# A side's remainder taken from the PSUM bank, rows rounded by VectorE, and the output bias added by TensorE

### What is the reference?

```python
x = _ln(rotated) * (1.0 + scale) + shift
q = (x @ Wq + bq)   # 16 heads of 16; k and v alike
scores = einsum('bhqd,bhkd->bhqk', q / sqrt(16), k) + attention_bias
probs = softmax(where(src_mask, -inf, scores))
ctx = einsum('bhqk,bhkd->bhqd', probs, v).reshape(B, S, D)
x = x + (ctx @ Wo + bo)
h = _ln(x) * g2 + beta2
return x + gelu(h @ W1 + b1) @ W2 + b2
```

### Which lines change?

A side's first part is cast by ScalarE directly from the bank, with the bias added; VectorE then takes the first remainder from the bank in one instruction (bank plus bias minus the first part), so that GpSimd only takes the second remainder. VectorE, not ScalarE, rounds the transposed rows of the next batches. The output bias becomes a product of a row of ones and a row of the bias on TensorE that starts the bank of each output projection, and GpSimd's additions of it to all rows go. The head whose mask TensorE adds is the second of four instead of the fourth, and the slots of the sides, of v, of the transposed rows and of the second output projection are moved.

```diff
@@ -68,31 +68,31 @@
 C_ID, C_FREQ, C_TURN, C_PHASE, C_ALL = 0, P, P + 1, P + 1 + 24, P + 1 + 48
 
-TURN_AT = [[13, 16], [11, 19], [11, 19]]
-SIDE_AT = [22, 27, 32, 37]
+TURN_AT = [[13, 17], [11, 20], [11, 20]]
+SIDE_AT = [23, 30, 38, 42]
 SIDES = [0, 2, 1, 3]
-V_AT = [25, 30]
+V_AT = [27, 34]
 NFULL = 3
 STATS_ORDER = [0, 2, 3, 1]
 COS_ORDER = [0, 2, 3, 1]
 NV = NT // 2
 
-OUT_AT = [5, 13]
+OUT_AT = [5, 14]
 
 
 ACT_LAG, DVE_LAG = 3, 4
 PV_AT, COPY_AT, CTX_TURN_AT, DENOM_AT, DIVIDE_AT = 4, 6, 7, 10, 10
 V_COPY_AT = 9
-HIGH_AT, LOW_AT, SIDE_BIAS_AT, V_BIAS_AT = 1, 1, 1, 1
-CAST_AT, REST_AT, CAST2_AT, REST2_AT = 2, 4, 5, 8
+HIGH_AT, LOW_AT, V_BIAS_AT = 1, 2, 2
+CAST_AT, REST_AT, CAST2_AT, REST2_AT = 1, 3, 5, 12
 RESIDUAL_AT = 5
 AGGREGATE_AT = 24
 HAT_AT, SCALE_AT, SHIFT_AT = [3, 4, 5, 6], 2, 3
-HAT2_AT, SCALE2_AT, SHIFT2_AT, ROW_AT = [44, 45, 46, 47], 13, 14, 16
+HAT2_AT, SCALE2_AT, SHIFT2_AT = [44, 45, 46, 47], 13, 14
 STORE_AT, STACK_AT, STACK2_AT = [14, 17], 17, [7, 11]
 
-ON_PE = 3
+ON_PE = 1
 W1_LOADS = [12, 13]
 FIRST_ON_PE = 2
 DVE_COPIES = [1, 4, 6]
@@ -135,7 +135,7 @@
         bank_ctx_t = bank_c[:, HALF:2 * HALF]
 
-        qk_full = sb("qk_full", [P, NFULL, S])
+        qk_rest = sb("qk_rest", [P, NFULL, S])
         xT_low = sb("xT_low", [P, NC, S], F32R)
         X = sb("X", [P, TILES, D])
         ctx_raw = sb("ctx_raw", [P, 2, HALF])
@@ -148,7 +148,7 @@
         w_o = sb("w_o", [P, NC, D])
         b_qk = sb("b_qk", [P, 4])
         bv_row = sb("bv_row", [P, D])
-        bo_row = sb("bo_row", [P, D])
+        bo_row = sb("bo_row", [1, D])
         b1_col = sb("b1_col", [P, NF])
         g2_col = sb("g2_col", [P, NC])
         beta2_col = sb("beta2_col", [P, NC])
...
...
@@ -348,7 +346,7 @@
         def pool_masks(b, u):
 
             blk, j, q = unit(u)
-            return b * POOL_MASKS + 3 * blk + j + 1 - 3 * FIRST_ON_PE
+            return b * POOL_MASKS + 3 * blk + j + 1 - (j > ON_PE) - 3 * FIRST_ON_PE
 
         def by_dve(u):
             return u % 8 in DVE_COPIES
@@ -427,17 +425,11 @@
                 eng.dma_start(term_rows[m, :, lo:hi + 1:step, :],
                               parts[:, part, m:m + 1, :].broadcast_to([P, n, S])).then_inc(stored[i], 16)
 
-        def first_rest(eng, s, m):
-
-            full = qk_full[:, s % NFULL, :]
-            eng.wait_ge(cast1, s + 1)
-            eng.tensor_tensor(full, full, parts[:, 0, m, :], ALU.subtract).then_inc(rest1, 1)
-
         def second_rest(eng, s, m):
 
-            eng.wait_ge(rest1, s + 1)
+            eng.wait_ge(qk_out, s + 1)
             eng.wait_ge(cast2, s + 1)
-            eng.tensor_tensor(parts[:, 2, m, :], qk_full[:, s % NFULL, :], parts[:, 1, m, :], ALU.subtract).then_inc(rest2, 1)
+            eng.tensor_tensor(parts[:, 2, m, :], qk_rest[:, s % NFULL, :], parts[:, 1, m, :], ALU.subtract).then_inc(rest2, 1)
 
         @block.sync
@@ -487,7 +479,7 @@
             stack(sp, 0, 1, first=True)
             store_parts(sp, 0, 1)
             sp.dma_start(w_o[:, :, :], wo.rearrange("(c p) n -> p c n", p=P)).then_inc(rows_in, 16)
-            sp.dma_start(bo_row[:, :], bo.rearrange("(o n) -> o n", o=1).broadcast_to([P, D])).then_inc(rows_in, 16)
+            sp.dma_start(bo_row[:, :], bo.rearrange("(o n) -> o n", o=1)).then_inc(rows_in, 16)
             sp.dma_start(b1_col[:, :], b1).then_inc(rows_in, 16)
             sp.dma_start(g2_col[:, :], g2).then_inc(rows_in, 16)
             sp.dma_start(beta2_col[:, :], beta2).then_inc(rows_in, 16)
@@ -560,13 +552,6 @@
                 pool.wait_ge(scaled_x, b)
                 dst = X[:, NT * b:NT * b + NT, :]
                 pool.tensor_tensor(dst, dst, row_scale(b)[:, :, D:2 * D].broadcast_to([P, NT, D]), ALU.add).then_inc(shifted_x, 1)
-
-            def add_bo(b):
-
-                pool.wait_ge(x_turned, NC * b + NC)
-                dst = X[:, NT * b:NT * b + NT, :]
-                pool.tensor_tensor(dst, dst, bo_row[:, :].rearrange("p (o d) -> p o d", o=1).broadcast_to([P, NT, D]), ALU.add)\
-                    .then_inc(wo_bias, 1)
 
             def turn_sine(b, i):
 
@@ -617,17 +602,10 @@
                         scale_x(b + 2)
                     if b + 2 < B and c == SHIFT2_AT:
                         shift_x(b + 2)
-                    if not last and c == ROW_AT:
-                        if b == 0:
-                            pool.wait_ge(rows_in, 16 * 5)
-                            add_bo(0)
-                        add_bo(b + 1)
                     for n, at in enumerate(SIDE_AT):
                         if not last:
                             if c == (at + REST2_AT) // 4:
                                 second_rest(pool, (b + 1) * NT + n, SIDES[n])
-                            if c == (at + REST_AT) // 4:
-                                first_rest(pool, (b + 1) * NT + n, SIDES[n])
 
             for b in range(B):
                 batch(b, b == B - 1)
@@ -695,32 +673,31 @@
             act.activation(b_qk[:, 0:2], b_qk[:, 0:2], ACT.Copy, scale=DH ** -0.5).then_inc(wscaled, 1)
             masks(0, 0, NT)
 
-            def round_xT(n, c, bank):
-                act.wait_ge(x_turned, NC * n + c + 1)
-                if n == 0:
-                    act.wait_ge(row_done, 2)
-                    act.wait_ge(normed, NT)
-                elif n == 1:
-                    act.wait_ge(shifted_x, 1)
-                act.wait_ge(qk_proj, NT * n)
+            def round_first(c, bank):
+                act.wait_ge(x_turned, c + 1)
+                act.wait_ge(row_done, 2)
+                act.wait_ge(normed, NT)
                 act.activation(xT_high[:, c, :], bank[:, :], ACT.Copy).then_inc(xT_rounded, 1)
 
-            def cast_first(s, m, b, first=False):
-                act.wait_ge(qk_out, s + 1)
+            def cast_first(s, m, b, bank, first=False):
+                act.wait_ge(qk_proj, s + 1)
                 if s == NT * b and not first:
                     act.wait_ge(stored_first, 16 * len(STORES))
                     for i in range(2):
                         act.wait_ge(stored[i], stored_before(b))
-                act.activation(parts[:, 0, m, :], qk_full[:, s % NFULL, :], ACT.Copy).then_inc(cast1, 1)
+                act.activation(parts[:, 0, m, :], bank[:, :], ACT.Identity, bias=b_qk[:, m:m + 1]).then_inc(cast1, 1)
 
             def cast_second(s, m):
-                act.wait_ge(rest1, s + 1)
-                act.activation(parts[:, 1, m, :], qk_full[:, s % NFULL, :], ACT.Copy).then_inc(cast2, 1)
+                act.wait_ge(qk_out, s + 1)
+                act.activation(parts[:, 1, m, :], qk_rest[:, s % NFULL, :], ACT.Copy).then_inc(cast2, 1)
 
             for c in range(NC):
-                round_xT(0, c, pair[c])
+                round_first(c, pair[c])
+            act.wait_ge(wscaled, 1)
+            cast_first(0, SIDES[0], 0, bank_e[0], first=True)
             for n, m in enumerate(SIDES):
-                cast_first(n, m, 0, first=True)
+                if n + 1 < NT:
+                    cast_first(n + 1, SIDES[n + 1], 0, bank_e[n + 1], first=True)
                 cast_second(n, m)
             for b in COS_ORDER[1:]:
                 cosines(b)
@@ -784,15 +761,12 @@
                     if not first and u in (OUT_AT[0], OUT_AT[1]):
                         copy_back(b - 1, OUT_AT.index(u))
                     if not last:
-                        for c in range(NC):
-                            if u == TURN_AT[b][c] + HIGH_AT:
-                                round_xT(b + 1, c, bank_m)
                         for n, at in enumerate(SIDE_AT):
                             s = (b + 1) * NT + n
                             if u == at + CAST2_AT:
                                 cast_second(s, SIDES[n])
                             if u == at + CAST_AT:
-                                cast_first(s, SIDES[n], b + 1)
+                                cast_first(s, SIDES[n], b + 1, bank_m)
 
             for b in range(B):
                 batch(b, b == 0, b == B - 1)
@@ -991,11 +965,13 @@
 
             def project_out(b, i):
                 pe.wait_ge(back_out, b * 2 + i + 1)
+                pe.matmul(bank_m[:, :].rearrange("p (q d) -> p q d", q=2), ones[:, :],
+                          bo_row[:, :].rearrange("o (q d) -> o q d", q=1).broadcast_to([1, 2, D]), start=True, stop=False)
                 for q in range(2):
                     for c in range(NC):
                         at = P * (2 * i + q)
                         mm = pe.matmul(bank_m[:, D * q:D * q + D], ctxT[:, c, at:at + P], w_o[:, c, :],
-                                       start=(c == 0), stop=(c == NC - 1))
+                                       start=False, stop=(q == 1 and c == NC - 1))
                 mm.then_inc(wo_done, 1)
 
             def batch(b, first, last):
@@ -1194,16 +1170,24 @@
                 dve.scalar_tensor_tensor(out=X[:, i, :], in0=X[:, i, :], scalar=rstd[:, i:i + 1],
```

(30 more changed lines are left out.)

### Where does the old version spend its time?

The page is one execution under the profiler, slowest core; times in us unless marked ns, Lnnn a source line. Parts: engine busy times, 40 slices in busy tenths (PEclk is TensorE's granted clock), DMA queues, the critical chain, the costliest instruction groups (busy, mean ns, idle before and its releaser), DMA issues.

```text
span 496.2 us, 9812 instructions
## 1 busy us (share of the span) xinstructions
PE 437.1 (88%) x3262; PEld 316.0 (64%) x3262; DVE 345.2 (70%) x959; ACT 356.9 (72%) x614; POOL 293.9 (59%) x245
## 2 busy tenths in 40 slices
PE   2694979999979998898999989988999789999997
PEld 1361647665656675566667656666676677888885
DVE  5688765777857867867776788779898656364542
ACT  5377976789877768988767899877999663627170
POOL 0292472799998079999906999987585341010000
PEclk9995899999999999999999999999999999999999
DMA  7989985769996556999765699998870200000001
GB/s 245 354 289 242 313 253 158 232 208 333 370 283 205 197 158 220 358 344 314 233 238 154 214 327 327 311 302 277 261 278 2 96 0 22 21 23 21 22 21 44
DMA packets 71302, 102.56 MB, mean 207 GB/s; under 512 B 4566, under 2 KB 37846, under 8 KB 71254
## 3 DMA queue, kind: packets, MB, share of 16 engines
q1 hardware_dynamic: 71250, 101.96, 65.0%
q10 hardware_dynamic: 4, 0.00, 0.0%
HBM read 87.26 MB, written 14.68 MB: 205 GB/s over the span
## 4 chain that ended last, share of the span: by engine, by line
PE 45%; POOL 22%; ACT 10%; DVE 9%; issue 8%; DMA 3%; SPq 2%; DVEq 0%; ACTq 0%; POOLq 0%
POOL ring L550 12%; PE bank_t L957 10%; PE bank_c L968 7%; PE bank_t L1062 6%; PE bank_s L942 5%; ACT scores L733 4%; POOL scores L575 2%; PE bank_m L997 2%; PE bank_c L1078 2%; PE bank_m L1078 2%; DVE scores L1269 2%; DMA probs<-in_x 2%; PE bank_m L886 2%; PE bank_m L876 2%; PE bank_s L1062 2%
## 5 line engine op out<-in xcount | busy, mean ns | idle before, releaser
L733 ACT ACTIVATE scores<-scores,row_low 128x512 f32<-128x512 f32 x256 | 177.5, 720 | 49.6 <-DVE row_low L1269 47.6
L1269 DVE CUSTOM_DVE_ANT_0 scores<-bank_s,ring 128x512 f32<-128x512 f32 x256 | 169.3, 684 | 55.5 <-PE bank_s L947 25.8
L550 POOL TENSOR_TENSOR ring<-ring,mask_add 128x1024 f32<-128x1024 f32 x90 | 193.3, 2148 | 0.0
L957 PE MATMUL bank_t<-cst,scores 128*128 128x128 f32 x1024 | 155.7, 275 | 7.0 <-ACT scores L733 3.2
L957 PEld LDWEIGHTS bank_t<-cst,scores 128*128 128x128 f32 x1024 | 125.8, 142 | 44.8 <-issue 10.1
L942 PE MATMUL bank_s<-stack_k,stack_q 96*128 96x512 bf16 x256 | 100.1, 391 | 21.3 <-DVE row_low L1269 16.5
L742 ACT ACTIVATE probs<-bank_t 128x512 f32<-128x512 f32 x160 | 93.6, 585 | 6.6 <-PE bank_t L957 6.6
L1279 DVE COPY probs<-bank_t 128x512 f32<-128x512 f32 x96 | 65.8, 686 | 0.5 <-PE bank_t L957 0.5
L968 PE MATMUL bank_c<-probs,V 128*32 128x256 f32 x1024 | 63.1, 388 | 1.5 <-issue 1.5
L942 PEld LDWEIGHTS bank_s<-stack_k,stack_q 96*128 96x128 bf16 x256 | 25.1, 98 | 49.9 <-DVE row_low L1269 31.6
L968 PEld LDWEIGHTS bank_c<-probs,V 128*32 128x32 f32 x1024 | 30.6, 111 | 24.2 <-issue 8.0
(11 more groups left out here) (150 smaller groups left out, 590.9 us busy)
## 6 DMA issues: line engine op xcount, KB each, us to landing
ring<-in_fside_Bx16xSxS SPq DMA_DIRECT2D x128, 512.0 KB, 6.3
stack_q<-term_rows SPq DMA_DIRECT2D x16, 384.0 KB, 4.1
stack_k<-term_rows SPq DMA_DIRECT2D x16, 384.0 KB, 6.0
term_rows<-parts SPq DMA_DIRECT2D x14, 384.0 KB, 5.5
term_rows<-parts SPq DMA_DIRECT2D x14, 256.0 KB, 5.2
term_rows<-parts SPq DMA_DIRECT2D x18, 128.0 KB, 5.0
probs<-in_x SPq DMA_DIRECT2D x4, 512.0 KB, 10.4
w_raw<-in_L_cond_W SPq DMA_DIRECT2D x2, 1024.0 KB, 6.5
```

What stands on the lines that cost most here:

```text
L550: pool.tensor_tensor(src, src, mask_add[:, bass.ds(b * NT + q, 2), :], ALU.add).then_inc(masked, 1)
L733: act.activation(scores[:, u % NSC, :], scores[:, u % NSC, :], ACT.Exp, scale=-1.0, bias=row_low[:, u % NSC:u % NSC + 1]).then_inc(exped, 1)
L957: mm = pe.transpose(t_bank(b, u)[:, P * k:P * k + P], scores[:, u % NSC, P * k:P * k + P], ident)
L1269: dve.tensor_tensor_reduce(out=scores[:, u % NSC, :], in0=s_bank(b, u)[:, :], in1=ring[:, slot_of(b, c), u % 4 // 2, u % 2, :], scale=-1.0 ...
```

### How long did it take before?

| | before |
| --- | --- |
| median of 3 runs | 496.72 us (496.55 to 496.83) |
| profiled execution: its time / its span | 497.98 us / 496.2 us |
| TensorE (PE) busy in the span | 437.1 us (88%) |
| VectorE (DVE) | 345.2 us (70%) |
| ScalarE (ACT) | 356.9 us (72%) |
| GpSimd (POOL) | 293.9 us (59%) |
| chain that ended last, by engine | PE 45%, POOL 22%, ACT 10%, DVE 9% |

### What was predicted before the run?

The prediction took GpSimd to bound the second half of each of the first three batches, with TensorE next. Its terms, -11 - 2 + 6 = -7 us, gave 490 us, range 482 to 498, faster with chance 0.73.

### What happened to the run time?

Run time went down by 3.1%.

| | before | after |
| --- | --- | --- |
| median | 496.77 us (496.55 to 498.17) | 481.85 us (479.55 to 483.65) |
| ratio, 95% interval | | 0.9691 (0.9638 to 0.9745) |
| profiled execution: time / span | 497.98 / 496.2 us | 483.65 / 481.8 us |
| PE, DVE, ACT, POOL busy | 437.1, 345.2, 356.9, 293.9 us | 441.8, 346.9, 354.0, 270.3 us |

The kernel became 15 us faster. The page's shares of the chain that ended last, after the change: GpSimd, 22% before, is nearly gone from it.

The account below looks back on a forecast made before the run.

Parts of the forecast that it names:

- GpSimd bounds the second halves, and its relief is worth 11 us there: Second halves of the first three batches: 6.8 us of GpSimd's work leaves the chain in each; gain capped at 11 us.
- The ceiling, TensorE's idle 4.4 us a batch: Second halves: gain ends where TensorE's idle time ends, 4.4 us in first and second batch, 2.2 us in third.
- a risk, 0.5 us of TensorE's waiting for the side's bank at four places: Three batches: side's bank held two units later, 6 us of waits; part of the 504 us slower case, slower 0.20.
- The rounding on VectorE saves 2 us: Transposed rows: ScalarE no longer hands rounded rows to VectorE, some 2 us gained, an estimate.
- a stretch where the prediction gave it slack: VectorE's two roundings per batch were said to lie where it has slack.
- Eight products of 0.87 us, 6 us in all: Output projections, loop and tail: eight 512-column products on TensorE's chain, about 0.87 us each, 6.9 us, counted as 6.

### Why was the prediction wrong?

The forecast was 490 us (482 to 498): faster, by a sum of 11 us from GpSimd's relief in the second halves of the batches, 2 us from the rounding, and 6 us lost to the bias products. The kernel takes 481.85 us. The direction held; the gain was twice the forecast, and the terms were wrong in size on both sides. That the direction held is in part luck: of some 25 us that the change gains, about 16 come from two terms that the sum left out.

**The main cause of the outcome.** The change is a gain of about 25 us and a loss of about 10 us. With the bias left on GpSimd and all else changed, the kernel takes 471.76 us, ratio 0.9477 against 0.9691. The gain has three main sources, each measured by a run of its own: the slots of the rows and of the second output projection (moved alone in the kernel before, 0.9788: 10 us), the sides' new way with the new slots of the sides and of v (alone in the kernel before, 0.9794: 10 us), and the place of the mask's product (put back at the fourth head in the kernel after: 488.19 us, 6 us lost). Against these stand the bias on TensorE, 10 us, and the rounding on VectorE, some 3 us (back on ScalarE: 479.21 us, by times alone not clear of the 481.85). In ratios these add up to 2.1 + 2.1 + 1.2 - 2.1 - 0.6 = 2.7%, against 3.1% measured; the remaining 2 us have not been traced to one of them, and the parts need not add, since two were measured in the kernel before and three in the kernel after. The row slots' share holds a fall of TensorE's clock: in the profiled execution of before the granted clock stood at 0.50 from 74 to 76 us, in the first batch, and the product with v there took 3.11 us instead of 1.86. The four profiled kernels with the old slots of the rows have that fall, the six with the new ones do not.

**"GpSimd bounds the second halves, and its relief is worth 11 us there": this step failed.** GpSimd worked 40.58 of 41 us from 187 to 228 us, and the chain ran through its additions. Yet with the first remainders alone taken from GpSimd, in the old slots, units 32 to 64 of the second batch took 38.72 us against 38.85 before, although GpSimd's work in them fell from 38.06 us to 33.72; with the whole change they took 39.47. The prediction also put all that was taken from GpSimd on the chain; of the twelve first remainders six stand there. With additions of nearly the same length put back on GpSimd in the kernel after, where nothing waits for them, units 24 to 60 did not change (46.47 against 46.49 us); what came back, 6 us, came from the largest additions, at the ends of batches. What the relief did was to make the moved slots pay. The sides' and v's slots alone took away VectorE's 14.3 us of waits on banks just being projected and still won only 2.7 us, because GpSimd, busy 21.00 of 21.0 us, then bounded the last quarter of the second batch. The remainders alone won 5.1 us, and VectorE kept 17.7 us of waits, 12.2 for ScalarE's cast of a side just projected and 5.5 for v. Together they won 10. The ceiling, TensorE's idle 4.4 us a batch, was also taken from the wrong stretch: the sides' gain lies in units 16 to 32 (27.57 to 23.74 us).

**The moved slots: this term was left out.** The prediction named them only as a risk, 0.5 us of TensorE's waiting for the side's bank at four places; after the change TensorE's waits from 60 to 390 us hold none for that bank. One unit for the second output projection and for the rows was worth 10 us. Before, that projection stood right behind the turn of the context, and VectorE waited 1.93 us for scores after the two; a unit later it waited 0.57 us. The largest share, 3.8 us, lies in units 12 to 24 of the first batch, which has no output projection: there VectorE had waited up to 4.6 us for rows to be rounded. The trace of before held this: its list of waits gives VectorE 11 us for rows that ScalarE had not rounded, 8.7 us for sides and 5.6 us for v. The prediction followed the chain through GpSimd and did not read VectorE's waits.

**The mask's place: this term was left out too.** TensorE does the same number of mask products with the second head's as with the fourth's, and the sum has nothing for it. In the last batch, which has no projections of a next one, a block of eight units fell from 8.43 to 8.00 us, and with the mask's product back at the fourth head it took 8.43 again. Before, TensorE ran ahead of VectorE behind six units without a mask product and waited 0.37 us for a score bank once a block; the mask products at the second head fill that gap.

**"The rounding on VectorE saves 2 us": the sign was wrong.** The hand-over from ScalarE was a real wait, but with the slots of the rows moved it shrinks by itself (11.0 us of waits to 3.9 with these slots alone), and VectorE's own copy costs about 1 us a batch, in a stretch where the prediction gave it slack: units 12 to 24 of the second batch took 17.31 us with it and 16.28 with ScalarE's.

**"Eight products of 0.87 us, 6 us in all": mis-sized.** Each took 1.05 us, and the output products behind it 1.93 instead of 1.73, 1.25 us in all. That 8 x 1.25 = 10.0 us is the loss that was measured (481.85 against 471.76) is luck. The profiled executions show what it is made of: 1.25 us at five of the loop's six output projections, 1.2 us in the tail, and 3.3 us for two falls of the granted clock to 0.50, the 1.2 GHz level, at two of the projections (3.55 and 3.16 us instead of 1.93), 10.7 us together. At the sixth, the first of the second batch, what the product costs and the stall of 3 us that goes when GpSimd no longer adds the bias cancel. The engine before one fall: TensorE had been busy 1.40 of 2.00 us and then ran products of one row. That the products bring the fall is not proved. But seven falls stand in the four profiled kernels with them, each at the first output projection of a batch, and none at an output projection in the six without.

The Trainium skill's page "TensorE: Matmul & The Clock Gate", section "Why this matters for your kernels", says that a single product that contracts 32 rows takes as long as one that contracts 128. The trace agrees in that one row is not cheaper than 128. It was dearer here: 1.05 us for 512 columns, where half of a projection over 128 rows, also 512 columns, took 0.87 (half of 1.73).

### What carries over to other kernels?

When engines run in order and meet in one bank, read the waits of the engine that paces the loop before pricing the busiest one: here VectorE's waits for a projection just issued, for rows just turned, and for scores behind two serial pieces stood where two moves of slots were worth 10 us each, the one by itself, the other only together with work taken from GpSimd. Price a moved slot and a moved product like a moved operation, since the same work in another place was worth 3 to 10 us. And a small operation put on the engine that bounds the loop can cost its full time: the bias product did so at five of the loop's six places.

A change with several parts is worth taking apart even when it wins: this one, with the bias left on GpSimd, takes 471.76 us instead of 481.85. Leaving the rounding on ScalarE as well was not run.

### What did the runs show of the hardware?

- A product of one row of ones with 512 f32 columns took 1.05 us on the chain, and the products of 256 columns behind it 1.93 us for eight records instead of 1.73.
- TensorE's granted clock fell to 0.50 for about 3 us inside a stretch in which the profile has it busy: 2.00 of 2.00 us from 222 to 224 us, after 1.40 of 2.00 us from 218 to 220. Such a fall at an output projection cost 1.65 us (units 8 to 12 of the fourth batch: 10.93 us with it, 9.28 without).
- GpSimd's additions of 128x512 (1.04 us) among its masks cost nothing where it had idle time behind them; two additions of 128x1024 (3.85 us) ahead of the first mask of a batch delayed VectorE by 3.9 us, their whole length.
